# Expert rows in tiles of 128, 128 and 64 instead of four of 80, with the destination row computed on GpSimd

## The chip, the cores and the metric

One NeuronCore of one Trainium2 chip runs the whole kernel. The metric is device time in microseconds (us) of one execution. The kernel before took 292.46 us (median of 3 runs, 292.39 to 292.58).

Engines are named as the profile names them: PE is TensorE (PEld its weight loads), DVE is VectorE, ACT is ScalarE, POOL is GpSimd, SP is the sync engine, which only issues transfers here. A trailing q (SPq) is an engine's queue.

## The reference

Cross attention on 4 x 256 tokens of width 256, then a layer norm and a mixture of experts. The part that matters is the mixture: each of 1024 tokens picks its two best of 8 experts, and for each of the two choices an expert keeps the first 160 tokens that picked it.

```python
for k in range(K):                       # K = 2 choices, cap = 160
    e = top_i[:, k]; w = top_p[:, k]
    pos = ...                            # place among the tokens that chose e
    keep = pos < cap
    buf = zeros((E, cap, D)).at[e, pos_c].set(xt * keep)
    h = gelu(buf @ w1 + b1)
    y = h @ w2 + b2 + gelu(buf @ wd) @ wu
    out += y[e, min(pos_c, cap - 1)] * keep * w
out += 0.2 * shared_expert(xt)
```

So an expert has 320 slots: 160 for first choices, then 160 for second choices.

## The kernel before, in words

The program is written engine by engine, with semaphores between them. After attention, each normed token (256 floats and two integers, the token's number and that number plus 1024) is scattered by POOL's indirect transfers into `xbuf`, 320 rows for each expert; unused slots hold an integer beyond the end of `ybuf`. Each matrix is split into a high and a low part, so a product takes three matmuls (`split3`, issued at L856).

One expert on PE (`expert`, L1190): eight groups of hidden units and one of the adapter into three PSUM banks in turn (`hidden`, L1088, 54 matmuls); then `rows_out` (L1172) for the expert before; then 54 matmuls into the output banks, with `rows_in` (L1159) for the next expert between them. `rows_in` turns the 320 rows of an expert, which lie in `xg` as four tiles of 80 rows, by PE transposes (L1168): for each half of the 256 columns and each tile, a stationary tile of 80 x 128 and a moving identity of 80 x 80. `rows_out` turns the result back (L1181): for each tile and half, a stationary tile of 128 x 80 and a moving identity of 128 x 128. ACT copies the two banks into `yw` (`results`, L798), and POOL scatters them into `ybuf` with one indirect transfer per tile (`send_rows`, L538), whose row numbers are read from `meta`: column 0 for the two tiles of first choices, column 1 for the other two.

ACT applies the GELU (L685) to each hidden group with a bias from `bexp`; PE's group m + 3 waits for the GELU of group m, since there are three banks (L1095). DVE splits each result into high and low (L1475, L1264), splits the raw weights, and with `up_low` (L1526) frees the adapter's buffer.

SP issues the loads in one fixed order (`step_loads`, L389). For step e it is: the rows `xg` of expert e + 1 (L329), two raw weight chunks, then a wait for `up_low`, the adapter `raw_ad` (L326), two more weight chunks (L323), the bias `bexp` of expert e + 1 (L387), and the `meta` of expert e (L334). Experts 3 to 6 run as two rounds of a hardware loop. The first rows, of expert 0, are loaded once all scatters into `xbuf` have landed (L383).

At the end PE runs two more groups of tokens through the shared expert, SP loads `ybuf` into `yk` (L418), and DVE, ACT and POOL combine.

Of the kernel before, what the change touches and what calls it, by code (L numbers as in the profile page):

```python
# [41 lines left out]
NT = T // P  # L42
KD = D // P
NH, HD, FD = 16, 16, 64
E = 8
CAP = int(T * 1.25 / E)
SLOTS = 2 * CAP
ST = 4
SP = SLOTS // ST
# [6 lines left out]
META = 2  # L56
ROW = D + META
# [46 lines left out]
def build_program(nc, x, ctx, attw, wch, adw, gw, bcol_d, bexp_d, brow_d, cst_d, dest_d, pre_d, xbuf, ybuf, out):  # L104
# [3 lines left out]
    with ExitStack() as stack:  # L108
        def sb(name, shape, dt, on=stack):
            return on.enter_context(nc.sbuf_tensor(name, shape, dt))  # L110

        def sem(name):
            return stack.enter_context(nc.semaphore(name))


        ps = [stack.enter_context(nc.psum_tensor(f"bank{i}", [P, 512], F32)) for i in range(8)]
# [3 lines left out]
        ident = cst[:, C_ID:C_ID + P]  # L120
# [4 lines left out]
        dest = sb("dest", [P, NT, 2], I32)  # L125
# [4 lines left out]
        rows = sb("rows", [P, NT, ROW], F32)  # L130
# [67 lines left out]
        ffn = ExitStack()  # L198
        yk = sb("yk", [P, 2, NT, D], F32, ffn)
        yw = [sb(f"yw{i}", [SP, ST, D], F32, ffn) for i in range(2)]  # L200
# [9 lines left out]
        xg = [sb(f"xg{i}", [SP, ST, D], F32, ffn) for i in range(2)]  # L210
        meta = [sb(f"meta{i}", [SP, ST, META], F32, ffn) for i in range(2)]
        xe_hi, xe_lo = sb("xe_hi", [P, KD, SLOTS], F32R, ffn), sb("xe_lo", [P, KD, SLOTS], F32R, ffn)
        ye = sb("ye", [P, KD, SLOTS], F32, ffn)
# [27 lines left out]
        meta_ids = sem("meta_ids")  # L241
# [78 lines left out]
        def _(eng):  # L320
# [6 lines left out]

            def load_rows(e, par):
                eng.dma_start(xg[par][:, :, :],  # L329
                              xbuf[bass.ds(e * SLOTS, SLOTS), 0:D].rearrange("(j p) c -> p j c", p=SP)  # L330
                              ).then_inc(xg_ld[par], 16)

            def load_meta(e, par):
                eng.dma_start(meta[par][:, :, :],  # L334
                              xbuf[bass.ds(e * SLOTS, SLOTS), D:ROW].rearrange("(j p) c -> p j c", p=SP)
                              ).then_inc(meta_ld[par], 16)
# [17 lines left out]
            eng.dma_start(dest[:, :, :], dest_d).then_inc(misc_ld, 16)  # L354
# [50 lines left out]
            step_loads(2, 0, 64)  # L405
            with eng.Fori(1, 3) as i:
                step_loads(2 * i + 1, 1, 64 * i)
                step_loads(2 * i + 2, 0, 64 * i + 64)
            eng.wait_ge(y_sent[1], 64 * (E // 2 - 1))
            load_meta(E - 1, 1)  # L410

            for i in range(2):
                eng.wait_ge(y_sent[i], 64 * (E // 2))
# [15 lines left out]
        def _(eng):  # L429
# [45 lines left out]
            for k in range(2):  # L475
                g.tensor_copy(rows[:, :, D + k].bitcast(I32), dest[:, :, k]).then_inc(meta_ids, 1)
# [60 lines left out]

            def send_rows(par):  # L538

                for j in range(ST):  # L540
                    choice = j // (ST // 2)
                    idx = meta[par][:, j, choice:choice + 1].bitcast(I32)
                    g.indirect_dma_start(out=ybuf, out_offset=bass.IndirectOffsetOnAxis(ap=idx, axis=0),  # L543
                                         in_=yw[par][:, j, :], in_offset=None,
                                         bounds_check=last_row, oob_is_err=False).then_inc(y_sent[par], 16)

            def expert(e, par, seen):
                eng.wait_ge(tout_evac, 2 * e)
                eng.wait_ge(meta_ld[1 - par], seen)
                send_rows(1 - par)  # L550

            for e in range(1, E - 1):
                expert(e, e % 2, 16 * ((e - 1) // 2) + 16)
            for par in range(2):
                eng.wait_ge(meta_ld[par], 16 * E // 2)
            eng.wait_ge(tout_evac, 2 * E - 2)
            send_rows(0)
            eng.wait_ge(tout_evac, 2 * E)
            send_rows(1)
# [7 lines left out]
        def _(eng):  # L567
# [230 lines left out]
            def results(e, par, sent):  # L798

                if sent is not None:  # L800
                    eng.wait_ge(y_sent[par], sent)
                for half, bank in ((0, ps[7]), (1, ps[5])):
                    eng.wait_ge(tout_full, 2 * e + 1 + half)
                    a.activation(yw[par][:, 2 * half:2 * half + 2, :],  # L804
                                 bank[0:SP, :].rearrange("p (j d) -> p j d", j=2), ACT.Copy).then_inc(tout_evac, 1)

# [25 lines left out]
            with eng.Fori(1, 3) as i:  # L832
                expert(2 * i + 1, 1, 16 * i + 16, sent=64 * i)
                expert(2 * i + 2, 0, 16 * i + 32, sent=64 * i)
            expert(E - 1, 1, 64, sent=64 * 3, last=True)
            gelu_groups(TAIL, range(2), S, shared_bias)
            results(E - 1, 1, 64 * 3)
# [12 lines left out]
        def _(eng):  # L850
# [320 lines left out]

            def rows_out(e):  # L1172

                eng.wait_ge(y_evac, 2 * e + 2)
                if not (isinstance(e, int) and e == 0):
                    eng.wait_ge(tout_evac, 2 * e)
                for j in range(ST):
                    bank = ps[7] if j < 2 else ps[5]
                    for d in range(KD):
                        c = (j % 2) * D + d * P  # L1180
                        ins = pe.transpose(bank[0:SP, c:c + P], ye[:, d, j * SP:j * SP + SP], ident)  # L1181
                    if j % 2:
                        ins.then_inc(tout_full, 1)
# [3 lines left out]
            rows_in(0, 0, 16)  # L1187
# [35 lines left out]
            expert(0, 0, 16, first=True)  # L1223
            with eng.Fori(0, 3) as i:
                expert(2 * i + 1, 1, 16 * i + 32)
                expert(2 * i + 2, 0, 16 * i + 32)
# [431 lines left out]
```

## Time and profile before

| | us |
|---|---|
| median of 3 runs | 292.46 |
| the profiled execution's own time | 291.73 |
| its span, first to last instruction | 289.9 |
| PE busy in the span | 275.8 (95%) |
| DVE busy | 225.0 (78%) |
| ACT busy | 190.1 (66%) |
| POOL busy | 117.0 (40%) |

The profile is one execution. "Idle before" in a row is how long the engine stood before that instruction, and behind the arrow stands what released it. Two numbers at the head of a row of a timeline are its start and its length in us. Matmuls are pipelined: the length of one is longer than the distance to the next, so the cost of a run of them is read from start to start, which is what the chain of waits lists.

### The profile page before, as it was taken

The page shows a single profiled execution, that of the slowest core. Times are in us where ns is not written, and L with a number is a line of the kernel's source. Part 1 is how long each engine was busy: PE and PEld are TensorE (multiplying, and loading weights), DVE is VectorE, ACT ScalarE, POOL GpSimd, SP SyncE. Part 2 cuts the span into 40 slices and gives each one's busy share as a digit, 9 for nine tenths or more (in the row PEclk, how much of TensorE's full clock was granted, in tenths as well). Part 3 has the DMA queues.
Part 4 walks back from the last instruction along what each step waited for, and adds up shares of the span by engine and source line. Part 5 has one row for each costly group of instructions (what it writes and reads, how often), then busy time and mean ns, then how long its engine had stood idle before and what let it go on. Part 6 is the DMA issues. An engine that isn't in the chain of part 4 may idle for free.

```text
span 289.9 us, 6021 instructions
## 1 busy us (share of the span) xinstructions
PE 275.8 (95%) x2074; PEld 267.0 (92%) x2074; DVE 225.0 (78%) x512; ACT 190.1 (66%) x391; POOL 117.0 (40%) x123
## 2 busy tenths in 40 slices
PE   7899999999999769999999999999999999999993
PEld 6888999999889659999999999999999999999992
DVE  2687797987899897979697795949779496927396
ACT  3787878969869353757494867749486675726280
POOL 2394765867668756500006060330406031045031
PEclk9999999999999999999999999999999999999999
DMA  7950349810202212351909356291835723011714
GB/s 218 349 218 2 111 160 332 300 71 0 72 3 95 89 38 88 92 183 33 293 34 273 116 178 214 75 256 74 258 124 177 223 83 107 3 32 44 246 45 145
DMA packets 27223, 39.54 MB, mean 136 GB/s; under 512 B 6609, under 2 KB 20823, under 8 KB 27200
## 3 DMA queue, kind: packets, MB, share of 16 engines
q1 hardware_dynamic: 24480, 35.11, 38.3%
q0 software_dynamic: 2304, 3.86, 4.0%
q8 instruction: 13, 0.21, 0.3%
q10 hardware_dynamic: 416, 0.27, 0.3%
q14 instruction: 10, 0.08, 0.1%
HBM read 29.59 MB, written 10.52 MB: 138 GB/s over the span
## 4 chain that ended last, share of the span: by engine, by line
PE 73%; DVE 12%; ACT 8%; issue 2%; DMA 2%; POOL 1%; SPq 0%; DVEq 0%; POOLq 0%
PE bank L856 66%; DVE h_lo L1264 4%; PE bank L1181 2%; DVE h_hi L1475 2%; DMA raw<-in_attw 2%; PE bank L1168 2%; DVE res L1571 1%; ACT xn L591 1%; ACT num L663 1%; ACT den L660 1%; PE bank L879 1%; PE bank L1220 1%; PE bank L987 1%; POOL o_lo L486 1%; DVE slot L1373 1%
## 5 line engine op out<-in xcount | busy, mean ns | idle before, releaser
L543 POOL DMA_INDIRECT ybuf<-yw,meta x32 | 35.0, 1092 | 111.7 <-ACT yw L804 104.4
L1475 DVE CAST h_hi<-h 128x320 fp32r<-128x320 f32 (+1 forms) x96 | 30.8, 321 | 31.2 <-ACT h L685 30.9
L1264 DVE TENSOR_TENSOR h_lo<-h,h_hi 128x320 fp32r<-128x320 f32 (+1 forms) x96 | 47.3, 493 | 3.3
L856 PE MATMUL bank<-h_hi,ew_hi 128*128 128x320 f32 x128 | 40.7, 318 | 0.0
L856 PE MATMUL bank<-xe_hi,ew_hi 128*128 128x320 f32 x128 | 40.0, 313 | 0.0
L856 PE MATMUL bank<-xe_lo,ew_hi 128*128 128x320 f32 x128 | 39.5, 309 | 0.0
L856 PE MATMUL bank<-h_hi,ew_lo 128*128 128x320 f32 x128 | 39.5, 309 | 0.0
L856 PE MATMUL bank<-h_lo,ew_hi 128*128 128x320 f32 x128 | 39.5, 308 | 0.0
L856 PE MATMUL bank<-xe_hi,ew_lo 128*128 128x320 f32 x128 | 39.5, 308 | 0.0
L1264 DVE TENSOR_TENSOR ew_lo<-raw,ew_hi 128x1024 fp32r<-128x1024 f32 x32 | 39.0, 1220 | 0.2
L685 ACT ACTIVATE h<-bank,bexp 128x320 f32<-128x320 f32 x64 | 31.8, 531 | 9.9 <-PE bank L856 4.9
L763 ACT ACTIVATE ew_hi<-raw 128x1024 fp32r<-128x1024 f32 x32 | 33.0, 1057 | 0.0
L685 ACT ACTIVATE h<-bank,bcol 128x256 f32<-128x256 f32 x32 | 14.8, 472 | 14.8 <-PE bank L856 14.8
L856 PEld LDWEIGHTS bank<-xe_hi,ew_hi 128*128 128x128 f32 x128 | 24.0, 188 | 0.5 <-ACT h L685 0.2
L856 PEld LDWEIGHTS bank<-h_lo,ew_hi 128*128 128x128 f32 x128 | 24.1, 188 | 0.0
L856 PEld LDWEIGHTS bank<-h_hi,ew_hi 128*128 128x128 f32 x128 | 24.1, 188 | 0.0
L856 PEld LDWEIGHTS bank<-xe_hi,ew_lo 128*128 128x128 f32 x128 | 24.0, 188 | 0.0
L856 PEld LDWEIGHTS bank<-xe_lo,ew_hi 128*128 128x128 f32 x128 | 24.0, 188 | 0.0
L856 PEld LDWEIGHTS bank<-h_hi,ew_lo 128*128 128x128 f32 x128 | 24.0, 188 | 0.0
L826 ACT ACTIVATE ye<-bank,bexp 128x320 f32<-128x320 f32 x16 | 7.6, 525 | 22.9 <-PE bank L1220 22.9
L505 POOL DMA_INDIRECT xbuf<-rows,slot_i x16 | 17.1, 1066 | 8.1 <-issue 4.3
L856 PE MATMUL bank<-xt_hi,sw_hi 128*128 128x256 f32 x64 | 18.5, 290 | 0.3 <-ACT h L685 0.2
(210 smaller groups left out, 835.8 us busy)
## 6 DMA issues: line engine op xcount, KB each, us to landing
raw<-in_wch SPq DMA_DIRECT2D x36, 512.0 KB, 6.5
xbuf<-pre SPq DMA_DIRECT2D x1, 2580.0 KB, 10.9
xg<-xbuf SPq DMA_DIRECT2D x8, 320.0 KB, 6.3
ybuf<-pre SPq DMA_DIRECT2D x1, 2048.0 KB, 16.4
yk<-ybuf SPq DMA_DIRECT2D x4, 512.0 KB, 5.7
raw<-in_attw SPq DMA_DIRECT2D x6, 256.0 KB, 5.7
raw_ad<-in_adw SPq DMA_DIRECT2D x9, 160.0 KB
res<-in_x SPq DMA_DIRECT2D x4, 256.0 KB, 6.8
```

The costliest lines, as they stand in the source:

```text
L486: g.tensor_tensor(o_lo[:, j, :], o32[:, j, :], o_hi[:, j, :], ALU.subtract).then_inc(o_split, 1)
L505: g.indirect_dma_start(out=xbuf, out_offset=bass.IndirectOffsetOnAxis(ap=slot_i[:, t, k:k + 1], axis=0), in_=rows[:, t, :], in_offset=None ...
L543: g.indirect_dma_start(out=ybuf, out_offset=bass.IndirectOffsetOnAxis(ap=idx, axis=0), in_=yw[par][:, j, :], in_offset=None, bounds_check= ...
L591: a.activation(dst(tt), res[:, TT * b + tt, :], ACT.Identity, scale=rs[:, tt:tt + 1], bias=nm[:, tt:tt + 1]).then_inc(s_out, 1)
L685: a.activation(h32[m][:, 0:n], ps[m % 3][:, 0:n], ACT.Gelu, bias=bias[:, m:m + 1]).then_inc(gelu_done, 1)
L763: a.activation(ew_hi[q][:, :], raw[q][:, :], ACT.Copy).then_inc(w_hi[q], 1)
L826: a.activation(ye[:, d, :], ps[3 + d][:, 0:SLOTS], ACT.Identity, bias=bexp[par][:, MH + d:MH + d + 1]).then_inc(y_evac, 1)
L856: ins = pe.matmul(dst, w, m, start=start and n == 0, stop=stop and n == len(pairs) - 1)
L1168: ins = pe.transpose(ps[5 + k][:, j * SP:j * SP + SP], xg[par][:, j, k * P:k * P + P], ident[0:SP, 0:SP])
L1181: ins = pe.transpose(bank[0:SP, c:c + P], ye[:, d, j * SP:j * SP + SP], ident)
L1264: return v.tensor_tensor(dst, src, hi, ALU.subtract)
L1475: v.tensor_copy(h_hi[:, m, 0:n], src[:, 0:n]).then_inc(h_hi_done, 1)
```

## The change

An expert's 320 rows now lie in three tiles of 128, 128 and 64 rows. `rows_in` and `rows_out` loop over three tiles, ACT copies 128 x 512 and then 64 x 256, POOL sends three indirect transfers instead of four. A load of rows or of `meta` becomes two transfers (256 rows, then 64), each adding 16 to its semaphore. Since the middle tile holds both first and second choices, the row number is no longer picked from two columns: both stored columns hold the token's number, and a constant per slot (0 or 1024) is added on POOL by `rows_of`, two int32 additions per expert, before the wait for ACT's copies.

```diff
-ST = 4
-SP = SLOTS // ST
+ST = 3
+REST = SLOTS - 2 * P
...
+            def load_slots(dst, e, cols, landed):
+                eng.dma_start(dst[:, 0:2, :],
+                              xbuf[bass.ds(e * SLOTS, 2 * P), cols].rearrange("(j p) c -> p j c", p=P)
+                              ).then_inc(landed, 16)
+                eng.dma_start(dst[0:REST, 2, :], xbuf[bass.ds(e * SLOTS + 2 * P, REST), cols]).then_inc(landed, 16)
+
             def load_rows(e, par):
-                eng.dma_start(xg[par][:, :, :], ...).then_inc(xg_ld[par], 16)
+                load_slots(xg[par], e, slice(0, D), xg_ld[par])
...
             def load_meta(e, par):
-                eng.dma_start(meta[par][:, :, :], ...).then_inc(meta_ld[par], 16)
+                load_slots(meta[par], e, slice(D, ROW), meta_ld[par])
...
+            def rows_of(e, par):
+                cols = dest[:, NT:NT + ST]
+                g.tensor_tensor(to_row[par][:, 0:2], meta[par][:, 0:2, 0].bitcast(I32), cols[:, 0:2], ALU.add).then_inc(rows_known, 1)
+                g.tensor_tensor(to_row[par][0:REST, 2:ST], meta[par][0:REST, 2:ST, 0].bitcast(I32), cols[0:REST, 2:ST], ALU.add).then_inc(rows_known, 1)
+                eng.wait_ge(rows_known, 2 * e + 2)
+
             def send_rows(par):
                 for j in range(ST):
-                    choice = j // (ST // 2)
-                    idx = meta[par][:, j, choice:choice + 1].bitcast(I32)
+                    n = P if j < 2 else REST
+                    idx = to_row[par][0:n, j:j + 1]
                     g.indirect_dma_start(out=ybuf, out_offset=bass.IndirectOffsetOnAxis(ap=idx, axis=0),
-                                         in_=yw[par][:, j, :], in_offset=None,
+                                         in_=yw[par][0:n, j, :], in_offset=None,
...
             def expert(e, par, seen):
+                eng.wait_ge(meta_ld[1 - par], seen)
+                rows_of(e - 1, 1 - par)
                 eng.wait_ge(tout_evac, 2 * e)
-                eng.wait_ge(meta_ld[1 - par], seen)
                 send_rows(1 - par)
...
+                a.activation(yw[par][:, 0:2, :], ps[7][:, :].rearrange("p (j d) -> p j d", j=2), ACT.Copy).then_inc(tout_evac, 1)
+                eng.wait_ge(tout_full, 2 * e + 2)
+                a.activation(yw[par][0:REST, 2, :], ps[5][0:REST, 0:D], ACT.Copy).then_inc(tout_evac, 1)
...
                     for j in range(ST):
-                        ins = pe.transpose(ps[5 + k][:, j * SP:j * SP + SP],
-                                           xg[par][:, j, k * P:k * P + P], ident[0:SP, 0:SP])
+                        n = P if j < 2 else REST
+                        ins = pe.transpose(ps[5 + k][:, j * P:j * P + n],
+                                           xg[par][0:n, j, k * P:k * P + P], ident[0:n, 0:n])
...
                     for d in range(KD):
                         c = (j % 2) * D + d * P
-                        ins = pe.transpose(bank[0:SP, c:c + P], ye[:, d, j * SP:j * SP + SP], ident)
+                        ins = pe.transpose(bank[0:n, c:c + P], ye[:, d, j * P:j * P + n], ident)
```

The semaphore counts follow (64 becomes 48 for an expert's scatters, 16 becomes 32 for its loads). POOL's last two experts, which were written out with a common wait for both `meta` loads, now run in the same loop as the others.

## Rows read from the trace of the kernel before

**Rows 1.** The page, part 1: busy us, share of the span, instructions of each engine.

```profile
PE 275.8 (95%) x2074; PEld 267.0 (92%) x2074; DVE 225.0 (78%) x512; ACT 190.1 (66%) x391; POOL 117.0 (40%) x123
```

**Rows 2.** Windows, one expert each: length, busy PE, PEld, DVE, ACT, POOL, clock, DMA, GB/s.

```profile
150.94:167.69 16.75, 16.75 (x123) 16.72 (x122) 13.18 (x27) 11.46 (x22) 4.92 (x4) 1.00 0.53 168
...
184.44:201.45 17.01, 17.01 (x122) 16.72 (x122) 12.85 (x26) 11.17 (x22) 5.01 (x4) 1.00 0.58 172
...
218.20:235.03 16.83, 16.83 (x122) 16.73 (x122) 12.86 (x26) 11.16 (x22) 5.01 (x4) 1.00 0.55 172
```

**Rows 3.** The chain that ended last, in order of time: start, us, engine, line.

```profile
69.85 0.44 PE bank L879 x4
...
172.08 0.56 PE bank L1168 x8
...
183.56 0.87 PE bank L1181 x8
```

**Rows 4.** Groups by line and shape: busy us, mean ns, idle before and its releaser.

```profile
L1181 PE MATMUL bank<-cst,ye 128*80 128x128 f32 x64 | 8.3, 272 | 0.0
...
L1168 PE MATMUL bank<-cst,xg 80*128 80x80 f32 x64 | 5.7, 232 | 0.0
...
L543 POOL DMA_INDIRECT ybuf<-yw,meta x32 | 35.0, 1092 | 111.7 <-ACT yw L804 104.4 <-issue 7.3
```

**Rows 5.** Timeline of ACT, an expert's first GELU: experts 3, 4, 5 and 6.

```profile
176.65 0.53 ACT L685 ACTIVATE h<-bank,bexp 128x320 f32<-128x320 f32 x1 [0.20 <-PE bank L856]
...
194.40 0.95 ACT L685 ACTIVATE h<-bank,bexp 128x320 f32<-128x320 f32 x2 [1.20 <-DMA bexp<-in_bexp]
...
210.68 1.12 ACT L685 ACTIVATE h<-bank,bexp 128x320 f32<-128x320 f32 x2 [0.47 <-DMA bexp<-in_bexp]
...
227.98 0.94 ACT L685 ACTIVATE h<-bank,bexp 128x320 f32<-128x320 f32 x2 [1.02 <-PE bank L856]
```

**Rows 6.** Timeline of SP's queue in step 3, from the bias of expert 4 on.

```profile
187.46 0.33 SPq L387 DMA_DIRECT2D bexp<-in_bexp  x1
188.08 0.33 SPq L334 DMA_DIRECT2D meta<-xbuf  x1
188.61 0.41 SPq L329 DMA_DIRECT2D xg<-xbuf  x1
189.31 1.75 SPq L323 DMA_DIRECT2D raw<-in_wch  x2
```

**Rows 7.** Expert 0's rows: SP's issues, landing (L329's fastest; `bexp`), PE's first transpose.

```profile
120.55 0.33 SPq L329 DMA_DIRECT2D xg<-xbuf  x1
120.93 0.47 SPq L387 DMA_DIRECT2D bexp<-in_bexp  x1
...
DMA to landing us min/median/max: 3.1/6.3/7.4
...
bexp<-in_bexp SPq DMA_DIRECT2D x1, 5.0 KB, 2.9
...
123.76 0.72 PE L1168 MATMUL bank<-cst,xg 80*128 80x80 f32 x8
```

**Rows 8.** Timelines of DVE and POOL: a wide POOL operation, then two small ones.

```profile
118.55 2.21 DVE L1264 TENSOR_TENSOR h_lo<-h,h_hi 128x256 fp32r<-128x256 f32 x1
...
119.17 1.30 POOL L448 TENSOR_TENSOR res<-res,brow 128x512 f32<-128x512 f32 x1
...
99.90 0.42 DVE L1264 TENSOR_TENSOR h_lo<-h,h_hi 128x256 fp32r<-128x256 f32 x1
...
99.78 0.24 POOL L513 TENSOR_SCALAR sd<-mv 128x2 f32<-128x2 f32 x1 [0.92 <-DVE mv L1271]
100.11 0.81 POOL L515 TENSOR_TENSOR rstd<-sd,minus_half 128x2 f32<-128x2 f32 x1
```

**Rows 9.** Timelines of SP and DVE near the end: the loads of `yk`, the first combine.

```profile
268.54 2.04 SPq L418 DMA_DIRECT2D yk<-ybuf  x4
...
275.78 1.67 DVE L1571 SCALAR_TENSOR_TENSOR res<-yk,prob,res 128x256 f32<-128x256 f32 x4
```

More of the change, by code:

```diff
@@ L199, in build_program @@
         yk = sb("yk", [P, 2, NT, D], F32, ffn)
-        yw = [sb(f"yw{i}", [SP, ST, D], F32, ffn) for i in range(2)]
+        yw = [sb(f"yw{i}", [P, ST, D], F32, ffn) for i in range(2)]
         h_hi, h_lo = sb("h_hi", [P, MH, SLOTS], F32R, ffn), sb("h_lo", [P, MH, SLOTS], F32R, ffn)
@@ L209, in build_program @@
         bexp = [sb(f"bexp{i}", [P, NB], F32, ffn) for i in range(2)]
-        xg = [sb(f"xg{i}", [SP, ST, D], F32, ffn) for i in range(2)]
-        meta = [sb(f"meta{i}", [SP, ST, META], F32, ffn) for i in range(2)]
+        xg = [sb(f"xg{i}", [P, ST, D], F32, ffn) for i in range(2)]
+        meta = [sb(f"meta{i}", [P, ST, META], F32, ffn) for i in range(2)]
+        to_row = [sb(f"to_row{i}", [P, ST], I32, ffn) for i in range(2)]
         xe_hi, xe_lo = sb("xe_hi", [P, KD, SLOTS], F32R, ffn), sb("xe_lo", [P, KD, SLOTS], F32R, ffn)
@@ L404, in _ @@
             step_loads(1, 1, 0)
[L405 removed]
+            step_loads(2, 0, 16 * ST)
             with eng.Fori(1, 3) as i:
[L407 to L409 removed]
+                step_loads(2 * i + 1, 1, 16 * ST * i)
+                step_loads(2 * i + 2, 0, 16 * ST * i + 16 * ST)
+            eng.wait_ge(y_sent[1], 16 * ST * (E // 2 - 1))
             load_meta(E - 1, 1)
             for i in range(2):
[L413 removed]
+                eng.wait_ge(y_sent[i], 16 * ST * (E // 2))
             yview = ybuf.rearrange("(k t p) d -> p k t d", k=2, p=P)
@@ L474, in _ @@
             eng.wait_ge(misc_ld, 32)
-            for k in range(2):
-                g.tensor_copy(rows[:, :, D + k].bitcast(I32), dest[:, :, k]).then_inc(meta_ids, 1)
+            for k in range(META):
+                g.tensor_copy(rows[:, :, D + k].bitcast(I32), dest[:, 0:NT]).then_inc(meta_ids, 1)
             def divide(b):
@@ L536, in _ @@
             add_sb2(B - 1)
+            def rows_of(e, par):
[3 more added lines that the diff above has]
+                eng.wait_ge(rows_known, 2 * e + 2)
             def send_rows(par):
                 for j in range(ST):
-                    choice = j // (ST // 2)
-                    idx = meta[par][:, j, choice:choice + 1].bitcast(I32)
+                    n = P if j < 2 else REST
+                    idx = to_row[par][0:n, j:j + 1]
                     g.indirect_dma_start(out=ybuf, out_offset=bass.IndirectOffsetOnAxis(ap=idx, axis=0),
-                                         in_=yw[par][:, j, :], in_offset=None,
+                                         in_=yw[par][0:n, j, :], in_offset=None,
                                          bounds_check=last_row, oob_is_err=False).then_inc(y_sent[par], 16)
             def expert(e, par, seen):
+                eng.wait_ge(meta_ld[1 - par], seen)
+                rows_of(e - 1, 1 - par)
                 eng.wait_ge(tout_evac, 2 * e)
-                eng.wait_ge(meta_ld[1 - par], seen)
                 send_rows(1 - par)
[L552 to L559, printed above, removed]
+            for e in range(1, E + 1):
+                expert(e, e % 2, 32 * ((e - 1) // 2) + 32)
             for n, t in enumerate(range(NT // 2, NT)):
@@ L801, in results @@
                     eng.wait_ge(y_sent[par], sent)
[L802 to L805, printed above, removed]
+                eng.wait_ge(tout_full, 2 * e + 1)
+                a.activation(yw[par][:, 0:2, :], ps[7][:, :].rearrange("p (j d) -> p j d", j=2), ACT.Copy).then_inc(tout_evac, 1)
+                eng.wait_ge(tout_full, 2 * e + 2)
+                a.activation(yw[par][0:REST, 2, :], ps[5][0:REST, 0:D], ACT.Copy).then_inc(tout_evac, 1)
             def expert(e, par, bias_seen, sent=None, first=False, last=False):
@@ L832, in _ @@
             with eng.Fori(1, 3) as i:
-                expert(2 * i + 1, 1, 16 * i + 16, sent=64 * i)
-                expert(2 * i + 2, 0, 16 * i + 32, sent=64 * i)
-            expert(E - 1, 1, 64, sent=64 * 3, last=True)
+                expert(2 * i + 1, 1, 16 * i + 16, sent=16 * ST * i)
+                expert(2 * i + 2, 0, 16 * i + 32, sent=16 * ST * i)
+            expert(E - 1, 1, 64, sent=16 * ST * 3, last=True)
             gelu_groups(TAIL, range(2), S, shared_bias)
-            results(E - 1, 1, 64 * 3)
+            results(E - 1, 1, 16 * ST * 3)
             gelu_groups(TAIL, range(2, NG), S, shared_bias)
@@ L1186, in _ @@
                 shared_out(1, 1, tt, half)
-            rows_in(0, 0, 16)
+            rows_in(0, 0, 32)
             shared_out(1, 1, 1, 1)
@@ L1221, in expert @@
                               start=False, stop=True).then_inc(y_full, 1)
-            expert(0, 0, 16, first=True)
+            expert(0, 0, 32, first=True)
             with eng.Fori(0, 3) as i:
-                expert(2 * i + 1, 1, 16 * i + 32)
-                expert(2 * i + 2, 0, 16 * i + 32)
+                expert(2 * i + 1, 1, 32 * i + 64)
+                expert(2 * i + 2, 0, 32 * i + 64)
             expert(E - 1, 1, None, last=True)
@@ L1640 @@
     cst[:, C_BASE:C_BASE + 2 * NT] = np.tile([0, CAP], NT)
-    dest = (np.arange(NT)[None, :, None] * P + r[:, None, None] + T * np.arange(2)[None, None, :]).astype(np.int32)
+    choice = np.where(np.arange(ST)[None, :] * P + r[:, None] < CAP, 0, T)
+    dest = np.concatenate([np.arange(NT)[None, :] * P + r[:, None], choice], 1).astype(np.int32)
     pre = np.zeros((P, ROW), np.int32)
```

15 lines of the change are left out of this document (5 added, 10 removed).

## The prediction

> **What bounds the kernel now.** I read the busy line first: PE works 275.8 of 289.9 us [rows 1], so a saving has to come from PE or from something PE waits for. The windows come next, cut at one expert each [rows 2]: PE is busy for the whole 16.75 us, while POOL works about 5 and DVE 13. A stage in which one engine never rests ends when that engine's instructions end, so every PE instruction removed there is worth its own start-to-start distance. The same rows show two experts that take longer with the same work, 17.01 and 16.83 us: PE lost 0.26 and 0.08 us to something. The chain of waits [rows 3] then says what the row turning costs, from start to start: 0.56 us for the eight transposes of rows_in, 0.87 us for the eight of rows_out. POOL's scatters stand far off the path: 104.4 us of idleness before them is spent waiting for ACT's copies [rows 4].
>
> The small losses come from ACT. The first GELU of an expert needs the bias, whose load is last in SP's burst. At expert 3 ACT idled 0.20 us before it, which is the ordinary wait for PE; at experts 4, 5 and 6 it idled 1.20, 0.47 and 1.02 us [rows 5]. The last row names PE as releaser, but PE's group was long done, so I read it as the bias again. Taking 0.20 off, the bias was late by 1.00, 0.27 and 0.82 us; PE lost 0.26, 0 and 0.08. The three banks thus forgive about 0.75 us of lateness, and the rest PE pays in full.
>
> **The change part by part.** *rows_out.* Six transposes replace eight. The moving side is still the identity of 128 columns [rows 4], and the stationary side goes from 80 to 128, 128 and 64 columns. The eight now take 0.87/8 = 0.109 us each; four transposes of exactly 128 x 128 by 128 take 0.44 us, 0.11 each [rows 3], so the width of the stationary side costs nothing. Two fewer for each of eight experts: 16 x 0.109 = **-1.74 us**, all on PE inside the chain.
>
> *rows_in.* Here the moving side is as wide as the tile, 8 x 80 = 640 columns before and 2 x (128 + 128 + 64) = 640 after. Four at 0.109 and two of 64 columns, which cost between 0.055 (half of 0.109) and 0.070 (0.56/8): 0.55 to 0.58 us against 0.56. I take **0**, bounds -0.1 to +0.2 for eight. These transposes follow each other every 0.070 us though each loads 128 weight columns, so loads do not set the pace. The Trainium skill (TensorE: Matmul & The Clock Gate, LDWEIGHTS) puts a load at columns/1.2 ns, 107 ns here. By that rule the loads would pace rows_in, and two fewer would save another 8 x 2 x 0.107 = 1.7 us; the trace disagrees.
>
> *Expert 0's rows.* The load was issued at 120.55 and took 3.1 us, so it landed at 123.65; PE's first transpose starts at 123.76 without a gap before it [rows 7]. There is no slack. After the change the last 64 rows go as a second transfer, issued one slot later. The nearest row is the bias in that very slot: issued at 120.93, landed 2.9 us later, at 123.83. So PE waits **+0.18 us**, bounds 0 (the smaller first part lands sooner) to 0.4 (a second issue as slow as the 0.47 there).
>
> *The other loads.* Two more issues per expert on SP, 0.33 to 0.41 us each [rows 6], stand behind the bias and ahead of the next two weight chunks, which go out at most about 0.8 us later. Those are not wanted until the next expert, over 10 us on; priced at 0, and 0.8 us late is still early. The scatters' wait for meta, now ahead of the wait for ACT, is hidden by the same 104.4 us of idleness; behind it stand only the three scatters.
>
> *The bias, again.* This is the cover that shrinks. The bias of expert e + 1 is released by DVE's work on expert e, which starts at that expert's first GELU; rows_out comes after that on PE. With rows_out shorter, PE asks 0.22 us sooner for a bias that comes no sooner. I follow it through. From first GELU to first GELU it took 194.40 - 176.65 = 17.75, then 16.28, then 17.30 us [rows 5]; PE's own period becomes 16.75 - 0.22 = 16.53. Expert 4: late by 1.00 + 0.22 = 1.22, PE loses 0.47 and 0.75 is carried on. Expert 5: 0.75 + 16.28 - 16.53 = 0.50, no loss. Expert 6: 0.50 + 17.30 - 16.53 = 1.27, loss 0.52. Together 0.99 against 0.34 now: **+0.65 us**. Bounds: -0.34, if earlier scatters relieve the queue and the wait goes, and +2.1, if DVE is held (below).
>
> *POOL's additions.* Sixteen tiny two-operand operations. On POOL itself they hide under the idleness. For DVE the nearest rows are of both kinds [rows 8]: a subtraction that usually takes 0.42 us took 2.21 while POOL ran 128 x 512 for 1.30; but beside POOL's operations of 128 x 2, at 99.78 and 100.11, DVE kept its 0.42. The additions are of the second size, so I price them at **0**; from above, two of 0.24 us per expert, or two of 0.81 by the two-operand row.
>
> The Trainium skill (SBUF — State Buffer, Who interferes with whom) says that a DVE instruction with two SBUF inputs and a POOL instruction that reads SBUF lock each other out for the whole instruction. The wide operation agrees; the small ones show no cost. The rule is the base of the slower rival.
>
> *POOL, ACT and the end.* Three scatters instead of four and a shorter second copy let yk be loaded earlier. It is issued at 268.54 and used at 275.78 [rows 9], so the last stage follows PE and no new wait appears; 0. If that cover were gone, the combine would wait, but the loads move forward with PE and by one scatter of 1.09 us more [rows 4].
>
> The sum: -1.74 + 0 + 0.18 + 0.65 = **-0.91 us**. Against the profiled execution's 291.73 that is 290.82; it stood 0.73 below the median, and the same shift on 292.46 gives **291.55 us**.
>
> **The rivals.** *One: the bias wait does not grow.* The scatters now send 128 rows at a time and start a little earlier, and so leave SP's burst more room; for it speaks that the bias is the last of that burst. Then -1.74 + 0.18: 290.9 us. Against it: all four scatters were issued before the bias landed, so the bytes ahead of it are the same.
>
> *Two: the loop through the bias eats the gain.* If each of these loops grows by 0.2 us (two more transfers on the ring, scatters denser in the burst), the same steps give lateness 1.42, 0.70 and 1.67, losses of 0.67, 0 and 0.92, +1.25 over now, 292.15 us; at 0.3 us the losses come to 1.89, +1.55, and the time to 292.45. For it: the gaps of 17.75 and 17.30 are already over the period. Against: nothing new stands ahead of the bias on SP's queue.
>
> *Three, slower: POOL's additions hold DVE.* They start when meta lands, just behind the bias, which is when DVE begins the chain that releases the next bias. If each addition holds DVE for its length, the loop grows by 2 x 0.24 = 0.48: losses of 0.95, 0.23 and 1.25, +2.09, 292.99 us; by 2 x 0.81 = 1.62 they come to 2.09, 1.37 and 2.39, 296.4 us. It decides from 0.3 us a loop on. Against it stands the 0.42 us of [rows 8].
>
> *Four: the wide transposes are no cheaper in sum*, 0.87 us for six: only the first rows' wait is left, 292.6 us. The row of 0.44 for four speaks against it.
>
> **How the numbers follow.** The measurement can tell about 0.2%, 0.58 us: faster is below 291.88, slower above 293.04. Chances: the forecast 0.42, rival one 0.25, two 0.22, three 0.07, four 0.04. Of the forecast's share some 0.06 falls above 291.88 through its bounds, and of rival two's 0.05 below it. Faster: 0.36 + 0.25 + 0.05 = 0.66; slower 0.07 (rival three); same the rest, 0.27. The range runs from 290.5 (rival one with rows_in at its lower bound and the present 0.34 partly gone) to 292.4 (nearly all of rival two); outside lie rivals three and four and a few of the others.
>
> **What would show it.** Right: rows_out at 0.65 us in the chain, rows_in at 0.55 to 0.58; expert windows of 16.53 us where the bias is in time; PE standing about 0.2 us before expert 0's transposes; idleness before the first GELU of experts 4 and 6 near 1.4 us, and PE gaps of about half a microsecond there. Wrong: DVE operations lengthened beside the additions; GELU idleness below 1 us (rival one) or above 1.6 (two, three); windows still of 16.75 us.

## The result and the profile after

| | before | after |
|---|---|---|
| median of 5 runs each, same chip, us | 292.58 | 294.69 (293.61 to 295.17) |
| ratio to before, 95% interval | | 1.0068, 1.0039 to 1.0096 |
| the profiled execution: its own time, its span | 291.73, 289.9 | 294.86, 293.0 |
| PE busy | 275.8 | 280.0 |

The change made the kernel slower by 0.7%. Timed a second time (below) it stood at 1.0104. The forecast was 291.55 us with a range of 290.5 to 292.4: sign and range were both wrong.

The page's part 1 of the kernel after, which answers to [rows 1]:

```profile
PE 280.0 (96%) x2042; PEld 268.0 (91%) x2042; DVE 225.5 (77%) x512; ACT 190.0 (65%) x391; POOL 111.8 (38%) x131
```

PE issues 32 instructions fewer and is busy 4.2 us longer, with less idleness (13.0 us of the span for 14.1). So the time was not lost in a wait of one engine for another. It has to be in the cost of PE's own instructions, and the chain of waits says which. One expert of the kernel after (start, us, engine, line; L1187 is rows_out, L1173 rows_in, L860 the matmuls), to be held against [rows 3]; two instructions of the adapter are left out:

```profile
186.01 0.66 PE bank L1187 x6
186.67 4.39 PE bank L860 x30
191.06 0.99 PE bank L1173 x6
192.05 2.85 PE bank L860 x18
...
195.19 7.93 PE bank L860 x54
```

rows_out went from 0.87 to 0.66 us, as forecast (0.65). rows_in went from 0.56 to 0.99 us, where 0.55 to 0.58 was forecast, and the 18 matmuls right behind it from 2.68 (the same stretch of the chain of before, at every expert) to 2.85, though none of them was touched. Together +0.60 us an expert against -0.21.

The window of the same expert shows it too (columns as in [rows 2]):

```profile
186.01:203.13 17.12, 17.12 (x119) 16.64 (x117) 13.04 (x27) 11.34 (x21) 3.81 (x5) 1.00 0.53 171
```

An expert takes 17.1 us. Before, 16.75 was the rule and 17.01 and 16.83 the exceptions. PE still counts as busy throughout, but look at PEld: before it lacked 0.03 us of a window of 16.75, now it lacks 0.48 of 17.12. The weight loads have gaps. Here is the timeline of PEld around rows_in in that expert (in brackets the idleness before an instruction; the row x3 is a load of 64 partitions and, merged with it, the two of 128 behind it):

```profile
190.61 0.19 PEld L860 LDWEIGHTS bank<-h_hi,ew_lo 128*128 128x128 f32 x1
190.75 0.29 PEld L1173 LDWEIGHTS bank<-cst,xg 128*128 128x128 f32 x2
191.21 0.40 PEld L1173 LDWEIGHTS bank<-cst,xg 64*128 64x128 f32 x3 [0.17 <-issue]
191.78 0.14 PEld L1173 LDWEIGHTS bank<-cst,xg 64*128 64x128 f32 x1 [0.17 <-issue]
191.98 0.19 PEld L860 LDWEIGHTS bank<-h_hi,ew_hi 128*128 128x128 f32 x1
```

Ahead of each of the two loads of 64 partitions PEld stands 0.17 us, released by "issue": no semaphore, transfer or other engine that the profile shows. The way back costs too. Here is PE's timeline at this place, first of the kernel before, then of the kernel after:

```profile
188.66 0.72 PE L1168 MATMUL bank<-cst,xg 80*128 80x80 f32 x8
189.18 0.39 PE L856 MATMUL bank<-h_hi,ew_hi 128*128 128x320 f32 x1
189.41 0.30 PE L856 MATMUL bank<-h_lo,ew_hi 128*128 128x320 f32 x1
```

```profile
190.90 1.15 PE L1173 MATMUL bank<-cst,xg 128*128 128x128 f32 x6
191.98 0.42 PE L860 MATMUL bank<-h_hi,ew_hi 128*128 128x320 f32 x1
192.24 0.32 PE L860 MATMUL bank<-h_lo,ew_hi 128*128 128x320 f32 x1
192.40 0.31 PE L860 MATMUL bank<-h_hi,ew_lo 128*128 128x320 f32 x1
```

From rows_in's first transpose to the first matmul behind it go 1.08 us (190.90 to 191.98), against 0.52 before (188.66 to 189.18). That matmul keeps the next waiting for 0.26 us, but before it was 0.23 already, where 0.147 is the ordinary distance. So by the starts 0.56 of the 0.60 us lie ahead of the first of the 18 matmuls; the chain cuts a little later than the starts, and so counts 0.17 of it with them. The last narrow transpose starts with its load, at 191.78, and the matmul follows 0.20 us later, where the transpose was priced at 0.055 to 0.070: this is the way back. The groups by shape (busy us, mean ns, idle before) sort the two candidates, rows_out's 64 stationary columns against rows_in's 64 partitions:

```profile
L1173 PEld LDWEIGHTS bank<-cst,xg 64*128 64x128 f32 x16 | 2.2, 135 | 2.7 <-issue 2.7
L1187 PEld LDWEIGHTS bank<-cst,ye 128*64 128x64 f32 x16 | 1.8, 111 | 0.0
```

rows_out's third tile, 128 partitions by 64 columns, waits for nothing in 16 loads. rows_in's third tile, 64 partitions, waits 2.7 us in 16 loads. So the tile that costs is rows_in's, with its stationary operand on 64 partitions, and not rows_out's.

Last, ACT's first GELU of experts 3 to 6, the row of the forecast's other big term, which answers to [rows 5]:

```profile
179.10 0.53 ACT L689 ACTIVATE h<-bank,bexp 128x320 f32<-128x320 f32 x1 [0.18 <-PE bank L860]
...
196.19 0.53 ACT L689 ACTIVATE h<-bank,bexp 128x320 f32<-128x320 f32 x1 [0.16 <-PE bank L860]
...
213.31 0.53 ACT L689 ACTIVATE h<-bank,bexp 128x320 f32<-128x320 f32 x1 [0.16 <-PE bank L860]
...
230.42 0.53 ACT L689 ACTIVATE h<-bank,bexp 128x320 f32<-128x320 f32 x1 [0.16 <-PE bank L860]
```

The idleness of 1.20, 0.47 and 1.02 us is gone: the bias is not late at any of them. PE, with the slower rows_in, also asks for it later; the runs below take that up.

The sum by stages: 8 x 0.60 = +4.8 for rows_in and what follows it, 8 x -0.21 = -1.7 for rows_out, -0.34 for the bias, together +2.8 us. The spans differ by 3.1 us. Of that 0.8 is a later start (PE reaches expert 0's rows at 124.69 us, before at 123.92), and from there to the end the kernels differ by 2.3 us (168.3 for 166.0), so the sum is almost half a microsecond too high. The start varies between executions, whatever the kernel: over all profiles PE reaches expert 0's rows between 123.56 us (the run with 65 rows) and 127.22 us (the run with 96). PE's clock goes with it: the six latest starts belong to the six profiles in which the granted clock is 0.95 in the window from 92 to 124 us, where the other seven have 1.00; and at the very start of the profile after, matmuls of 256 columns stand 0.21 us apart until 10.6 us, where before they stand 0.12 apart from 9.5 us on. So from here on stages are compared and not single spans.

### The profile page after: what moved, and what is told of

The parts are those of the page before. It is cut to its first block, busy times and chain, and to the rows that moved or that the text cites. A ratio compares the mean times of both kernels' runs of the same rounds, so it can differ in the third digit from the quotient of the medians.

```text
span 293.0 us, 5998 instructions
## 1 busy us (share of the span) xinstructions
PE 280.0 (96%) x2042; PEld 268.0 (91%) x2042; DVE 225.5 (77%) x512; ACT 190.0 (65%) x391; POOL 111.8 (38%) x131
## 4 chain that ended last, share of the span: by engine, by line
PE 78%; DVE 9%; ACT 7%; issue 2%; POOL 1%; DMA 1%; SPq 0%; DVEq 0%; POOLq 0%
PE bank L860 69%; PE bank L1173 3%; DVE h_lo L1270 2%; PE bank L1187 2%; PE bank L883 2%; DMA cst<-in_cst 1%; DVE res L1577 1%; DVE h_hi L1481 1%; ACT num L667 1%; ACT den L664 1%; PE bank L1226 1%; PE bank L1015 1%; PE bank L991 1%; ACT xn L595 1%; POOL o_lo L489 1%
## 5 line engine op out<-in xcount | busy, mean ns | idle before, releaser
L552 POOL DMA_INDIRECT ybuf<-yw,to_row x24 | 27.3, 1137 | 76.4 <-ACT yw L809 71.5
L860 PE MATMUL bank<-h_hi,ew_hi 128*128 128x320 f32 x128 | 40.8, 319 | 0.0
L860 PE MATMUL bank<-xe_hi,ew_lo 128*128 128x320 f32 x128 | 39.6, 309 | 0.0
L860 PE MATMUL bank<-xe_hi,ew_hi 128*128 128x320 f32 x128 | 39.6, 309 | 0.0
L860 PE MATMUL bank<-h_hi,ew_lo 128*128 128x320 f32 x128 | 39.6, 309 | 0.0
L860 PE MATMUL bank<-h_lo,ew_hi 128*128 128x320 f32 x128 | 39.6, 309 | 0.0
L860 PE MATMUL bank<-xe_lo,ew_hi 128*128 128x320 f32 x128 | 39.6, 309 | 0.0
L860 PEld LDWEIGHTS bank<-h_hi,ew_hi 128*128 128x128 f32 x128 | 24.0, 188 | 0.5
L860 PEld LDWEIGHTS bank<-h_lo,ew_hi 128*128 128x128 f32 x128 | 24.1, 188 | 0.0
L860 PEld LDWEIGHTS bank<-xe_hi,ew_hi 128*128 128x128 f32 x128 | 24.1, 188 | 0.0
L860 PEld LDWEIGHTS bank<-xe_lo,ew_hi 128*128 128x128 f32 x128 | 24.1, 188 | 0.0
L860 PEld LDWEIGHTS bank<-xe_hi,ew_lo 128*128 128x128 f32 x128 | 24.0, 188 | 0.0
L860 PEld LDWEIGHTS bank<-h_hi,ew_lo 128*128 128x128 f32 x128 | 24.0, 188 | 0.0
L508 POOL DMA_INDIRECT xbuf<-rows,slot_i x16 | 17.1, 1067 | 8.1 <-issue 4.3
L860 PE MATMUL bank<-xt_hi,sw_hi 128*128 128x256 f32 x64 | 18.5, 290 | 0.3 <-ACT h L689 0.2
```

The costliest lines, as they stand in the source:

```text
L508: g.indirect_dma_start(out=xbuf, out_offset=bass.IndirectOffsetOnAxis(ap=slot_i[:, t, k:k + 1], axis=0), in_=rows[:, t, :], in_offset=None ...
L860: ins = pe.matmul(dst, w, m, start=start and n == 0, stop=stop and n == len(pairs) - 1)
```

## The experiments

Three theories of the loss were set against each other. **Switch**: a PE instruction on 64 partitions or fewer runs the array in another arrangement, and PE pays at each passage there and back. **Narrow**: a narrow tile is slow by its size, wherever it stands. **POOL** (rival three of the prediction): the additions hold DVE. The Trainium skill has a sentence for the first (TensorEngine Tiling (Array Packing), Key Properties): "Mode switching requires drain: Changing tiling mode (not just tile) drains the TensorE"; the same page of the Trainium skill (When to Use Tiling) counts a contraction of up to 64 as its case of 2x row tiling. No run here shows the mode itself; the runs show the price of a passage and the width at which it begins, and for rows_in's tiles of 64, 65 and 96 rows they agree.

### Two narrow transposes side by side

```diff
-                for k in range(KD):
-                    for j in range(ST):
+                for j in range(ST):
+                    for k in range(KD):
...
-                    ins.then_inc(tin_full, 1)
+                        if j == ST - 1:
+                            ins.then_inc(tin_full, 1)
```

The kernel after, with the same six transposes in another order: four of 128, then both of 64.

> The changed kernel with one edit: in rows_in the two transposes of the 64-row tile stand side by side at the end, instead of one behind each pair of 128-row transposes; same instructions, same columns. In the changed kernel rows_in takes 0.99 us and the 18 matmuls behind it 2.85 us, 3.84 together, against 0.56 + 2.68 = 3.24 before. Switch theory (PE loses about 0.15 us each time it passes between operands on 128 and on 64 partitions, four passages per expert): two passages are left, 3.84 falls to about 3.5, and the span by about 2.2 us against the changed kernel. Narrow theory (a transpose of 64 columns is too short to cover its own weight load, wherever it stands): no change, 3.84. POOL theory (the additions or the split loads are what costs): no change.

Measured: 292.2 us, ratio to before 1.0013 (0.9984 to 1.0042). The chain of this kernel, PEld's timeline at the same place, and the group of the narrow loads:

```profile
189.26 0.70 PE bank L1173 x6
189.96 2.83 PE bank L860 x18
```

```profile
188.95 0.50 PEld L1173 LDWEIGHTS bank<-cst,xg 128*128 128x128 f32 x4
189.62 0.20 PEld L1173 LDWEIGHTS bank<-cst,xg 64*128 64x128 f32 x2 [0.17 <-issue]
```

```profile
L1173 PEld LDWEIGHTS bank<-cst,xg 64*128 64x128 f32 x16 | 1.6, 137 | 1.3 <-issue 1.3
```

rows_in and the 18 matmuls take 3.53 us, against 3.84 after and 3.24 before. The order alone halves the loss, and there is one wait of 0.17 us instead of two (1.3 us in 16 loads, after 2.7). The second narrow load, behind a narrow one, waits for nothing. So it is the passage that costs, 0.30 us for one trip there and back, and not the narrow transpose.

### The third tile a little wider: 96 rows, and 65

```diff
+WIDE = 96
...
-                        n = P if j < 2 else REST
+                        n = P if j < 2 else WIDE
```

The load of the third tile takes as many rows (the surplus ones belong to the next expert, and nothing reads them). All else is the kernel after, but for a larger fill of `xbuf` at the start.

> The changed kernel with the third tile of rows_in loaded and transposed 96 rows wide (32 rows of the next expert come along and are not used; xbuf has 128 rows more at its end, filled like the rest). rows_out, the scatters and POOL's additions stay as in the change. Switch theory: no operand on 64 partitions is left, so rows_in takes 4 x 0.109 + 2 x 0.082 = 0.60 us, the 18 matmuls behind it 2.68, and the time falls below the kernel before, by 0.5 to 1.2 us. Narrow theory: 96 columns instead of 64 cover 0.027 us more each, so rows_in stays near 0.95 us and the kernel slower than before. POOL theory: still slower than before by about 1 to 2 us.

Measured: 290.18 us, ratio 0.9923 (0.9893 to 0.9953). rows_in took 0.61 us for 64 more columns, the next 18 matmuls 2.67. With 65 the surplus is one row:

```diff
-WIDE = 96
+WIDE = 65
```

> The kernel after, with the third tile of rows_in loaded and turned 65 rows wide instead of 64 (one row of the next expert, which nothing reads later). Theory (a PE instruction on 64 partitions or fewer runs the array in another mode, and each passage between modes makes it drain): with 65 the cost is gone, rows_in 0.56 to 0.58 us and the next 18 matmuls 2.67, the period of an expert 16.55 us, the time 1.4 to 2.4 us below before. Rival (a narrow operand is slow by its size): 65 is as slow as 64, rows_in 0.98 and the next 18 matmuls 2.85, the period 17.1 us, the time 0.6 us or more above before.

Measured: 290.4 us, ratio 0.9946 (0.9918 to 0.9975). Of this kernel first two stretches of the chain, then one expert's window, then the group of the narrow loads (columns as above):

```profile
204.28 0.56 PE bank L1174 x6
204.84 2.69 PE bank L861 x18
```

```profile
166.83:183.36 16.53, 16.53 (x119) 16.51 (x118) 13.02 (x27) 11.23 (x22) 3.79 (x5) 1.00 0.52 173
```

```profile
L1174 PEld LDWEIGHTS bank<-cst,xg 65*128 65x128 f32 x16 | 2.2, 140 | 0.0
```

One row more, and rows_in falls from 0.99 to 0.56 us, the matmuls behind it from 2.85 to 2.69, the idleness of the 16 loads from 2.7 to 0.0, and the kernel goes from slower than before to faster. Narrow falls: a transpose does not get cheaper by half for having a 65th row. The window is the 16.53 us that the prediction had for experts whose bias is in time. What stays open: rows and moving columns of a transpose change together, so these runs do not tell 64 partitions from 64 moving columns. That the wait stands ahead of the load, whose shape holds only the partitions, speaks for the partitions; so does a bf16 matmul of 64 moving columns on 128 partitions in the kernel before (L1052), which starts 0.12 us behind a matmul of 256, the ordinary distance. Against a rule that knows partitions alone stands another row of the kernel before, of the matmuls that keep PE busy at its start (64 stationary and 64 moving columns on 128 partitions):

```profile
L1011 PEld LDWEIGHTS bank<-ones 128*64 128x64 f32 x46 | 4.4, 197 | 1.6 <-POOL minus_half L433 1.1 <-issue 0.5
```

The 0.5 us are two waits of 0.33 and 0.17, each right behind transposes of 128. So a wait of the same kind also stands ahead of operands on 128 partitions, and what the array does in it is not shown.

### The additions alone

```diff
-                    choice = j // (ST // 2)
-                    idx = meta[par][:, j, choice:choice + 1].bitcast(I32)
+                    idx = to_row[par][:, j:j + 1]
```

The kernel before, four tiles of 80, with only the row numbers from two additions on POOL.

> The kernel before, with nothing of the change but the row numbers: one stored column, the constant added on POOL by two small int32 additions per expert, four tiles of 80 rows. Theory (the 64-row transposes cost the time; the additions are free): windows of one expert 16.75 to 17.0 us as before, the first GELU of experts 4 to 6 still idles 1.2, 0.5 and 1.0 us, DVE's operations beside the additions keep their length (0.42 us for a 128 x 256 subtraction), the time within 0.2% of before. Rival three (POOL's additions hold DVE): DVE operations beside them 0.2 to 0.8 us longer, the loop through the bias 0.5 us or more longer, the time 2.1 us or more above before.

Measured: 292.12 us, ratio 0.998 (0.9953 to 1.0007), every expert's period 16.74 us. Why nothing happens is to be seen in the timelines of POOL and of DVE, in the kernel after:

```profile
195.19 0.19 POOL L543 TENSOR_TENSOR to_row<-meta,dest 128x2 int32<-128x2 int32 x1 [3.00 <-DMA meta<-xbuf]
195.34 0.18 POOL L544 TENSOR_TENSOR to_row<-meta,dest 64x1 int32<-64x1 int32 x1
```

```profile
192.73 0.88 DVE L1270 TENSOR_TENSOR xe_lo<-bank,xe_hi 128x320 fp32r<-128x320 f32 x2
196.76 0.33 DVE L1481 CAST h_hi<-h 128x320 fp32r<-128x320 f32 x1 [3.14 <-ACT h L689]
```

They last 0.37 us together and fall into a pause of DVE of 3.14 us, while it waits for the first GELU; those of the other seven experts fall into pauses of DVE too. So the price of 0 was right, but not for the reason that the prediction gave: here nothing runs on DVE that they could hold. In the additions alone one of the sixteen overlaps a DVE operation, by 0.06 us: a cast, which kept its 0.33 us. Whether such an addition would hold a DVE operation of two inputs was not tested. In this run the GELU idled 0.72 and 0.59 us at experts 5 and 6, which was not expected to move at all; the next runs ask why.

### Tiles of 128, 96 and 96, and the two sides apart

```diff
-REST = SLOTS - 2 * P
+REST = (SLOTS - P) // 2
+TILES = ((0, P), (P, REST), (P + REST, REST))
```

The whole change, with tiles that stay over 64 rows; loads, copies and scatters follow.

> The change with tiles of 128, 96 and 96 rows instead of 128, 128 and 64: three tiles, two loads each, POOL's additions, all as in the change, but no operand on 64 partitions. Switch theory: rows_in 0.55 us, rows_out 0.65, the 18 matmuls 2.68; an expert's period 16.53 us where the bias is in time. Then the prediction's other steps can be seen: ACT idles about 1.4 us before the first GELU of experts 4 and 6, PE loses about 0.5 us at each, and the kernel is 0.9 us (0.3%) faster than before; 1.6 us faster if the bias wait does not grow. Narrow theory: 96 columns still lose most of it, about as slow as the change. POOL theory: slower than before.

Measured: 290.24 us, ratio 0.9927 (0.9899 to 0.9956): 0.7% faster than before, with six transposes on each side and no tile on 64 partitions. This and the variants with 96 and 65 rows beat both kernels; the runs don't tell the three apart. Of the chain, one expert:

```profile
189.64 0.55 PE bank L1174 x6
190.19 2.67 PE bank L861 x18
...
201.09 0.66 PE bank L1188 x6
```

The bias was late by little (idleness of 0.35 and 0.43 us at experts 3 and 4, 0.17 at the next two), and with it loaded ahead of the wait for the adapter's buffer no idleness above 0.22 us was left:

```diff
-                load_expert_weights(e + 1)
-                if sent is not None:
-                    eng.wait_ge(y_evac, 2 * e)
-                load_bias(e + 1, 1 - par)
+                def bias():
+                    if sent is not None:
+                        eng.wait_ge(y_evac, 2 * e)
+                    load_bias(e + 1, 1 - par)
+                load_expert_weights(e + 1, bias)
```

> Tiles of 128, 96 and 96, and SP loads the bias of the next expert before it waits for up_low, not as the last of the burst. If the bias limits the saving as the prediction says, the idleness before the first GELU goes to the ordinary 0.2 us at every expert, every window is 16.53 us, and the time is 0.6 to 1.0 us below that of tiles 128, 96, 96 alone, about 1.9 us below the kernel before. If the bias wait does not grow, the gain over tiles 128, 96, 96 alone is at most the 0.3 us that PE loses to it in the kernel before.

Measured: 290.3 us, ratio 0.9948 (0.9922 to 0.9973). No gain over the run before it: in this form of the kernel the bias costs nothing. The same edit on the kernel before:

> The kernel before, with only the bias issued ahead of the wait for the adapter's buffer. It prices the bias wait in full. Theory: every window of an expert is 16.75 us, ACT idles 0.15 to 0.20 us before each expert's first GELU, and PE gains the 0.26 + 0.08 us lost before, 0.1% of the time, which a timing of this kernel cannot tell from nothing. Rival (the bias wait holds more than PE's gaps show): 0.3% or more faster.

Measured: 292.38 us, ratio 0.9997 (0.9969 to 1.0024), the first GELU of experts 1 to 7 at 0.15 to 0.23 us of idleness. PE's stretch of 54 matmuls takes 7.95 us at experts 2 to 7, where before it took 8.21 at expert 4 and 8.03 at expert 6. That fits the third of a microsecond that PE's gaps showed; the timing alone only excludes that the bias wait held more than 0.9 us.

To see which half of the change relieved the bias, each was run alone, with tiles of 128, 96 and 96 on the one side and four of 80 on the other. First the in side, on the kernel before:

```diff
-                    for j in range(ST):
-                        ins = pe.transpose(ps[5 + k][:, j * SP:j * SP + SP],
-                                           xg[par][:, j, k * P:k * P + P], ident[0:SP, 0:SP])
+                    for j, (c, n) in enumerate(TILES):
+                        ins = pe.transpose(ps[5 + k][:, c:c + n],
+                                           xg[par][0:n, j, k * P:k * P + P], ident[0:n, 0:n])
```

> The kernel before, with only the rows' load and rows_in in tiles of 128, 96 and 96; rows_out, ACT's copies, the four scatters of 80 rows and their row numbers stay. It asks why the bias no longer comes late. Scatter theory (fewer, wider scatters leave SP's burst more room): nothing of that is here, so the bias lands 6.2 to 6.8 us after its issue and the first GELU of experts 4 to 6 idles about 1.2, 0.5 and 1.0 us, PE losing 0.3 us. Load theory (the rows' load over 96 to 128 partitions in place of 80 lands sooner, and what follows on the queue with it): the bias lands in under 5.7 us and that idleness falls below 0.45 us. Either way rows_in 0.55 and rows_out 0.87 us, the period 16.75 us and the time within 0.2% of before.

Measured: 292.16 us, ratio 0.9989 (0.9959 to 1.002). The bias landed a median 5.4 us after its issue (before 6.2), and idleness above 0.28 us was at none of experts 1 to 7, with all four scatters as before.

Then the out side, on the kernel with tiles of 128, 96 and 96:

```diff
-                load_slots(xg[par], e, slice(0, D), xg_ld[par])
+                eng.dma_start(xg[par][:, :, :],
+                              xbuf[bass.ds(e * SLOTS, SLOTS), 0:D].rearrange("(j p) c -> p j c", p=SP)
+                              ).then_inc(xg_ld[par], 16)
```

> The mirror: the kernel with tiles of 128, 96 and 96 for rows_out, the copies, the meta loads and three scatters with POOL's additions, but the rows loaded and turned in four tiles of 80 as before. rows_out 0.66 and rows_in 0.56 us, the period 16.53 us. Scatter theory: the bias lands in under 5.7 us, the first GELU of experts 4 to 6 idles below 0.45 us, and the time is 1.7 to 2.1 us below before. Load theory: the bias lands 6.2 us or more after its issue, the idleness grows to about 1.4, 0.7 and 1.5 us as the prediction had it, PE loses about 0.5 us each at experts 4 and 6, and the time is about 1.1 us below before.

Measured: 290.92 us, ratio 0.9958 (0.993 to 0.9986), rows_out 0.66 and rows_in 0.56. Here the bias is late again, at experts 1, 4 and 5, with three scatters; it landed a median 6.0 us after its issue. ACT's timeline of this kernel:

```profile
144.99 0.94 ACT L693 ACTIVATE h<-bank,bexp 128x320 f32<-128x320 f32 x2 [0.82 <-DMA bexp<-in_bexp]
...
194.92 0.95 ACT L693 ACTIVATE h<-bank,bexp 128x320 f32<-128x320 f32 x2 [1.15 <-DMA bexp<-in_bexp]
...
210.93 1.15 ACT L693 ACTIVATE h<-bank,bexp 128x320 f32<-128x320 f32 x2 [0.43 <-DMA bexp<-in_bexp]
```

A second profile of the kernel before tells how much of this belongs to one execution:

> The kernel before, a second profile of it, to see whether the bias wait belongs to the kernel or to one execution. Load theory (the rows' load over 80 partitions holds up what follows it on the queue): idleness above 0.4 us before the first GELU of at least two experts again, PE losing 0 to 0.4 us in all. If it is chance of one execution: 0.15 to 0.2 us at every expert, as after.

Measured: idleness of 1.07 and 0.60 us at experts 4 and 6, 0.30 or less at the others, PE's stretch longer only at expert 4 (8.09 us for 7.95). So the wait is the kernel's, its size and place the execution's. Counted over all profiles, idleness above 0.4 us before the first GELU of experts 1 to 7: where the rows are loaded over 80 partitions (before twice, the additions alone, the out side alone; the run with the bias moved left out), 11 of 28. Where they are loaded over 128 and the rest over 64 to 96 (after twice, side by side, 96, 65, tiles of 96, the in side alone), 2 of 49. Of these 49, 21 (after twice, side by side) are of kernels with the slow rows_in, where PE asks later; without them it is 2 of 28. So the late bias goes with the load of the rows, ahead of it in the same burst, and not with the number of scatters. By what path is open: in the additions alone, with the rows over 80 partitions, the bias too landed a median 5.4 us after its issue, and was late at two experts. The issues to landing (KB each, median us), of the kernel before and of the one with the in side alone:

```profile
xg<-xbuf SPq DMA_DIRECT2D x8, 320.0 KB, 6.3
...
bexp<-in_bexp SPq DMA_DIRECT2D x8, 5.0 KB, 6.2
```

```profile
xg<-xbuf SPq DMA_DIRECT2D x8, 192.0 KB, 4.9
xg<-xbuf SPq DMA_DIRECT2D x8, 128.0 KB, 4.1
...
bexp<-in_bexp SPq DMA_DIRECT2D x8, 5.0 KB, 5.4
```

Whether it is the wider spread over partitions or the split in two transfers that speeds the rows was not separated.

### The changed kernel again

> The changed kernel once more, unchanged, to size what it lost. Theory (64-partition transposes): rows_in 0.99 and the next 18 matmuls 2.85 us again, no bias wait, the period 17.11 us; by the stages +4.8 - 1.7 - 0.3 = +2.8 us, 0.9% above before, with the start of the kernel as in before. If the first profile's longer start belongs to the change, 1.1 to 1.2% above before, and the first 92 us are again 0.7 us longer.

Measured: 295.67 us, ratio 1.0104 (1.0063 to 1.0145). rows_in 0.99 and the next 18 matmuls 2.85 us again, no bias wait, span 292.9 us against 290.1 of the second profile of before: +2.8, of which 0.3 is the start and 2.5 lie behind it. 2.5 of 292.4 us is 0.86%, and the intervals of both timings hold it. The longer start does not belong to the change: the run with 65 rows, whose start is that of after but for the fill of `xbuf`, reached expert 0's rows at 123.56 us, sooner than both profiles of before (123.92 and 124.23).

## Why the prediction was wrong

**The step that failed** is "rows_in": "I take 0, bounds -0.1 to +0.2 for eight". It measured +4.8 us for eight, with the matmuls behind included. The step reckoned with the moving columns (640 before and after) and with the number of loads, and took its prices from rows of 80 and 128 partitions. That each lone transpose of the tile on 64 partitions costs PE a passage there and back, 16 times 0.30 us, is in none of these rows. It is also the one term large enough to turn the sum: with it at 0, as at 65 rows, the kernel is 0.5% faster, and at 96 rows 0.7 to 0.8%.

The trace of before held a row that could have told it, and the prediction did not look there. Two transposes of the gate's values (L1042) stand on 8 partitions among the shared expert's matmuls of 256 columns, which follow each other every 0.12 us. The timeline of PE there, kernel before:

```profile
108.24 0.28 PE L856 MATMUL bank<-sw_lo,h_hi 128*128 128x256 f32 x1
108.35 0.28 PE L856 MATMUL bank<-sw_hi,h_lo 128*128 128x256 f32 x1
108.56 0.28 PE L1042 MATMUL bank<-cst,lgt 8*128 8x8 f32 x2
108.77 0.39 PE L856 MATMUL bank<-sw_hi,h_hi 128*128 128x256 f32 x1
109.00 0.27 PE L856 MATMUL bank<-sw_lo,h_hi 128*128 128x256 f32 x1
```

From 108.35 to 109.00 go two matmuls, 0.24 us, and the two transposes; at the 0.070 us of rows_in's wider ones those are at most 0.14. What is left, 0.65 - 0.38 = 0.27 us, is an estimate of one trip there and back, and as after the narrow start comes late: 0.21 us behind the last wide one. Sixteen of them make +4.3 us, and the forecast would have been slower than before.

**rows_out** was right: 0.66 us for 0.65, -1.7 us in sum; the 64 stationary columns of its third tile cost nothing.

**Expert 0's rows**, +0.18: measured 0. The second part was issued at 121.69, and PE's first transpose starts at 124.53, 0.13 us behind the last matmul at 124.40, where 0.12 is the ordinary distance. It landed within the 2.84 us between, sooner than the 2.9 taken from the bias in that slot.

**The bias again**, +0.65: measured -0.34 against the first profile of before, -0.14 against the second. The lateness did not grow, it went: rival one's outcome, but not by the scatters that rival one gave for it, since with all four of them and the new load of the rows it went too. In the kernel after, PE also asks 0.37 us later at every expert; how much of the -0.34 is due to that was not separated. And where that load stayed as it was while PE asked sooner (the out side alone), the idleness of experts 4 to 6, 1.15, 0.43 and 0.16 us, did not reach the 1.4, 0.7 and 1.5 expected: following one execution's lateness from expert to expert built a term on rows that the next execution does not repeat.

**POOL's additions**, 0: right in price, as told above. **The other loads, copies and scatters**, 0: right; nothing in the chain of after stands on them.

**The rivals.** The one that had the sign, rival three, had the wrong mechanism. Rival four, wide transposes no cheaper, fell by rows_out. No rival held what happened: that the third tile of rows_in, at 64 rows instead of 80, costs PE a passage. The Trainium skill states (TensorEngine Tiling (Array Packing), Key Properties) that a change of mode drains PE, and the prediction did not weigh that sentence. By its own steps, with rows_in at 0 and rival one for the bias, the forecast was 290.9; the tiles of 65 and 96 rows measured 290.2 to 290.4.

## What to carry to other kernels

Look at the partitions of every PE operand that a change reshapes, not only at columns and counts: tiles of 128, 96 and 96 are worth 0.7% here and 128, 128 and 64 cost 0.7 to 1.0%, because each lone transpose on 64 partitions costs 0.30 us of passage. Where narrow ones can't be avoided, put them side by side: one trip for two halved the loss. And search the trace for the nearest row in shape before a step is priced at nothing, even where that row belongs to another stage.

## What was not expected of the hardware

- The price of a passage: 0.30 us for a trip there and back, with weight loading idle for 0.17 us ahead of the narrow operand, and from 65 rows to 64 a step and not a slope (idleness of 16 loads 0.0 and 2.7 us).
- The profile counts PE as busy through it (17.12 of 17.12 us). Only PEld's gaps (16.64) and the distance between starts show it, so "PE is never idle" did not mean that its instructions kept their price.
- The rows' load of 320 KB over 80 partitions took 6.3 us to land; the same bytes as 192 KB over 96 and 128 KB over 128 partitions took 4.9 and 4.1. Over the five profiles with 80 partitions the medians lie between 5.6 and 6.6 us.
